# One decoder layer: the second batch's value products move from step 0 to steps 4 to 6, in place of constant products

## The edit

Batch 1's four value products leave step 0. One goes to the end of step 4, one to step 5, two to step 6. The constant products ahead of the k selections in steps 4 and 5 and the two each in steps 6 and 7 go; a constant product is put ahead of batch 1's q product in step 7. ScalarE copies batch 1's values in step 7 instead of step 0, behind the exponentials of unit 1 and the copy of that q, and ahead of the exponentials of unit 2. The wait for these copies stands ahead of the first product into `o_bank` in step 9 instead of ahead of the constants of step 6.

```diff
--- before.py
+++ after.py
@@ -59,7 +59,7 @@
 
 STATS_1 = 2
 
-FILLED = (6, 7)
+V1_AT = {4: (0,), 5: (1,), 6: (2, 3)}
 
 
 CHAIN = ("oT", "hT", "attn", "x2T", "router")
@@ -587,7 +587,7 @@
                         copy_q(1)
                     else:
                         empty(item)
-                if n == 0:
+                if n == max(V1_AT) + 1:
                     v_of(1)
                 if n == 37:
                     tanh_of(0)
@@ -1081,8 +1081,12 @@
                 g, cp = divmod(w, 2)
                 b, s = divmod(g, SETS)
                 pe.wait_ge(slot_act, taken_by_act(("half", 2 * w + 1, 1)))
-                if w % 4 == 0 and w and cc == 0:
-                    pe.wait_ge(o_moved, w // 4)
+                if w % 4 == 0 and cc == 0:
+                    if w:
+                        pe.wait_ge(o_moved, w // 4)
+                    else:
+                        pe.wait_ge(v_ready, 2)
                 for j in range(4):
                     last = nc.tensor.matmul(o_bank[32 * j:32 * j + 32, 0:T], v_aug[:, b, 2 * cp + cc, 4 * I_OF[s] + j, :],
                                             probs[:, w % 3, j, cc, :], start=(w % 4 == 0 and cc == 0),
@@ -1187,8 +1191,6 @@
                 kind, i = item
                 dst = take_slot(item)
                 if kind in ("k0", "k1"):
-                    if n > 3:
-                        keep_busy(dst, 1)
                     last = k_select_into(dst[:, :], int(kind == "k1"), i)
                 elif kind == "q0":
                     last = q_select_into(dst[:, 0:T], 0, i)
@@ -1198,6 +1200,7 @@
                 elif kind == "x1T":
                     last = x1_transposed_into(dst, 1)
                 elif kind == "q1":
+                    keep_busy(dst, 1)
                     last = q_proj_into(dst, 1)
                 last.then_inc(slot_full, 1)
 
@@ -1209,19 +1212,14 @@
                     scores_t(unit_of(n))
                 for item in SIDE.get(n, ()):
                     side(n, item)
-                if n == 0:
-                    v_proj(1, range(SC))
+                if n in V1_AT:
+                    v_proj(1, V1_AT[n])
                 if n == CHAIN_AT[0][2]:
 
                     attn_out(0)
                 for g in range(B * SETS):
                     if n == max_step(g):
                         max_rows(g)
-                if n in FILLED:
-                    if n == FILLED[0]:
-
-                        pe.wait_ge(v_ready, 2)
-                    keep_busy(o_bank, 2)
                 if n == FIRST_EXPERT - 1:
                     for part in EARLY_UP[n]:
                         up(*part)
```

## The computation

```python
x = layernorm(x + where(kept(x), x[:, ::-1], 0))   # the 128 rows with the highest router value are kept
q, k, v = x @ Wq + bq, ctx @ Wk + bk, ctx @ Wv + bv    # for each of 16 heads
x = layernorm(x + concat(softmax(q @ k.T / sqrt(8)) @ v) @ Wo + bo)
x = layernorm(x + ffn_shared(x) + sum_over_top2(prob[e] * ffn[e](x)))   # ffn: (silu(x Wg) * (x Wu)) Wd
```

## Baseline

| What | Before |
|---|---|
| median of 3 runs | 121.56 us (121.53 to 121.62) |
| the profiled execution's own time | 121.71 us |
| its span in the trace | 120.0 us |
| TensorE busy | 111.8 us (93%) |
| VectorE busy | 91.9 us (77%) |
| ScalarE busy | 73.7 us (61%) |
| GpSimd busy | 51.2 us (43%) |
| TensorE in the chain that ended last | 80% of the span |
| TensorE's granted clock, mean | 0.995 of full speed |

### Its profile

One profiled execution on the slowest core, in us unless ns is written; L12 is line 12 of the kernel. 1 busy time (PEld: TensorE's weight loads), 2 busy tenths in 40 slices (PEclk: granted clock), 3 DMA queues, 4 the chain that ended last, 5 costly groups with the idle time before them and its releaser, 6 DMA issues.

```text
span 120.0 us, 2670 instructions
## 1 busy us (share of the span) xinstructions
PE 111.8 (93%) x972; PEld 84.9 (71%) x972; DVE 91.9 (77%) x194; ACT 73.7 (61%) x161; POOL 51.2 (43%) x105
## 2 busy tenths in 40 slices
PE   5998899899999999999999999999999999999920
PEld 5965565576555545555555577999999999999920
DVE  6599969867778998988944357975996799965672
ACT  0967568587789998988787563445465524645200
POOL 7852260708988959568502000222433204422211
PEclk9999999999999999999999999999999999999997
DMA  1847698000000000000000000000000000100001
GB/s 38 251 149 280 172 425 347 12 0 0 0 5 5 0 0 5 0 0 0 5 0 0 0 5 0 0 0 5 0 0 0 3 0 8 44 0 0 5 0 44
DMA packets 2877, 5.43 MB, mean 45 GB/s; under 512 B 432, under 2 KB 2224, under 8 KB 2480
## 3 DMA queue, kind: packets, MB, share of 16 engines
q1 hardware_dynamic: 2000, 4.40, 10.3%
q10 hardware_dynamic: 864, 0.85, 2.2%
HBM read 4.99 MB, written 0.26 MB: 44 GB/s over the span
## 4 chain that ended last, share of the span: by engine, by line
PE 80%; issue 5%; DVE 5%; DMA 4%; ACT 2%; POOL 1%; POOLq 1%; SPq 0%; DVEq 0%
PE ring L1163 21%; PE o_bank L1087 15%; PE e_bank L1180 11%; PE ring L1029 9%; PE e_bank L1063 8%; DMA flip_sb<-x_flip_dram 4%; PE e_bank L946 2%; PE e_bank L1072 2%; PE e_bank L951 2%; DVE junk L680 1%; PE e_bank L947 1%; PE e_bank L1075 1%; PE e_bank L1124 1%; PE e_bank L929 1%; PE e_bank L1107 1%
## 5 line engine op out<-in xcount | busy, mean ns | idle before, releaser
L879 DVE TENSOR_REDUCE neg_max<-ring 128x2 f32<-128x1024 f32 x32 | 38.0, 1222 | 6.4 <-PE ring L1029 6.3
L516 ACT ACTIVATE probs<-e_bank 128x512 f32<-128x512 f32 x64 | 34.2, 596 | 8.1 <-PE e_bank L1063 7.5
L409 POOL TENSOR_TENSOR x<-x,scaled 128x256 f32<-128x256 f32 x14 | 10.4, 743 | 30.3 <-ACT scaled L560 17.9
L1087 PE MATMUL o_bank<-probs,v_aug 128*32 128x256 f32 x256 | 20.2, 391 | 0.0
L1063 PE MATMUL e_bank<-q_max,k_band 32*128 32x256 f32 x128 | 19.0, 326 | 0.3 <-ACT q_max L507 0.3
L1180 PE MATMUL e_bank<-wd_sb,ctx_sb 128*128 128x128 f32 x140 | 18.3, 274 | 0.0
L1180 PEld LDWEIGHTS e_bank<-wd_sb,ctx_sb 128*128 128x128 f32 x140 | 17.0, 191 | 0.0
L1029 PE MATMUL ring<-k_band,q_band 32*128 32x512 f32 x64 | 15.9, 493 | 0.3 <-ACT k_band L451 0.2
L821 DVE SCALAR_TENSOR_TENSOR silu<-tanh_sb,ring 128x512 f32<-128x512 f32 x18 | 12.3, 685 | 4.7 <-ACT tanh_sb L544 4.5
L829 DVE TENSOR_TENSOR ctx_sb<-ring,silu 128x512 f32<-128x512 f32 x18 | 12.5, 692 | 3.6 <-PE e_bank L1180 3.2
L560 ACT ACTIVATE scaled<-e_bank,weight 128x128 f32<-128x128 f32 x24 | 7.5, 365 | 11.8 <-PE e_bank L1180 11.8
(11 more groups left out here) (168 smaller groups left out, 200.7 us busy)
## 6 DMA issues: line engine op xcount, KB each, us to landing
wg_sb<-w_gate_dram SPq DMA_DIRECT2D x1, 1152.0 KB, 5.0
wu_sb<-w_up_dram SPq DMA_DIRECT2D x1, 1152.0 KB, 9.0
wd_sb<-w_down_dram SPq DMA_DIRECT2D x1, 1152.0 KB, 11.3
ctx_sb<-ctx_t_dram ACTq DMA_DIRECT2D x2, 256.0 KB, 5.4
flip_sb<-x_flip_dram SPq DMA_DIRECT2D x2, 128.0 KB, 5.2
x_sb<-x_rows_dram ACTq DMA_DIRECT2D x1, 128.0 KB, 4.2
x_sb<-x_rows_dram SPq DMA_DIRECT2D x1, 128.0 KB, 5.1
out_dram<-x SPq DMA_DIRECT2D x1, 128.0 KB, 1.8
```

The lines of the kernel that those rows point to most:

```text
L409: nc.gpsimd.tensor_tensor(x2_b, x2_b, scaled[:, m % 2, :], ALU.add).then_inc(added, 1)
L516: nc.scalar.activation(probs[:, w % 3, 2 * jp + half, :, :], src[:, :].rearrange("p (c t) -> p c t", c=2), ACT.Exp, scale=SCALE).then_inc( ...
L879: nc.vector.tensor_reduce(neg_max[:, g, t, 2 * jp:2 * jp + 2], ring[n % 2][:, :, :], AX.X, ALU.max, negate=True).then_inc(maxima, 1)
L1087: last = nc.tensor.matmul(o_bank[32 * j:32 * j + 32, 0:T], v_aug[:, b, 2 * cp + cc, 4 * I_OF[s] + j, :], probs[:, w % 3, j, cc, :], start= ...
```

## Expected

The prediction took TensorE to bound the chain of waits almost wholly: 0.89 + 0.22 = 1.11 us saved, less 0.2 to 0.4 us given back, a gain of about 0.8 us: 120.75 us, range 120.4 to 121.4 us.

## On the chip

Run time went down by 0.75%.

The changed kernel takes 120.53 us (median of 4 runs, 120.49 to 121.07) against 121.55 us before. The ratio is 0.9925, 95% interval 0.9906 to 0.9944: faster by about 1.0 us, inside the stated range.

The account below looks back on a forecast made before the run.

Parts of the forecast that it names:

- Step 0, 0.89 us of TensorE's time: Step 0 loses four value products, which stand in the chain of waits on TensorE: 0.89 us saved.
- In steps 4 to 6 four value products of the same size replace four constants, which is no gain: In steps 4 to 6, four value products take the place of four equally long constant products: no gain.
- Step 7, one constant product fewer, 0.22 us: Step 7 loses two constant products and gets one, which saves 0.22 us on TensorE.
- Part of it comes back in steps 7 to 9: In steps 7 to 9, later q and ScalarE's moved value copies give back 0.2 to 0.4 us of 1.11.
- The first reason: In step 7, the constant ahead of batch 1's q delays that product and GpSimd's split of q by 0.22 us.
- The second: ScalarE's value copies, about 0.65 us, precede unit 2's exponentials, where 0.48 us was idle; step 9's q selection waited for those.
- The clock: TensorE idles in steps 8 and 9, its clock halves for some 3 us: 122.3 us; slower by over 0.2%: 0.09.

## Looking back

### Why the prediction was right, and which of its steps were not

The main cause is step 0. Batch 1's four value products stood there in the chain of waits with 0.89 us of TensorE's time. With them gone, step 1's scores start 0.89 us earlier, which is most of the 1.02 us between the medians. With four constant products put in their place, and all else as changed, step 1's scores start 0.88 us later again, the last scaling of the output rows 0.82 us later, and the time was 121.52 us against 121.56 us before.

The prediction forecast a gain of about 0.8 us. Measured were 1.02 us between the medians, and 1.08 us in the profiled executions. There, as in all that follows, starts are counted from the start of step 0's scores, and the end is the last scaling. Taken step by step:

- **Step 0, 0.89 us of TensorE's time: right.** The trace gives 0.89, to the hundredth.
- **"In steps 4 to 6 four value products of the same size replace four constants, which is no gain": wrong.** The constants stood ahead of the k selections in steps 4 and 5, the value products stand behind them. ScalarE waits for step 5's selection, and unit 0's transposed scores in step 6 wait for ScalarE: 0.96 us of the chain of waits before the change lie there on ScalarE, though the prediction took that chain to run almost wholly along TensorE. Those transposed scores start 1.13 us earlier, 0.24 more than step 0 explains. With the value products of steps 4 and 5 put ahead of the selections they start 0.24 us later, and the end is 0.21 later. The number of products was counted, not which of them somebody waited behind.
- **Step 7, one constant product fewer, 0.22 us: the size right, the path wrong.** Step 8's scores gain 0.22 us more (1.35 in all), but step 9's q selection waits for GpSimd's split of batch 1's q, and that for ScalarE's exponentials of unit 1 and the copy of that q. Before the change, too, the selection started 0.14 us after the split's end, as it does now. The saving became idle time: TensorE's products now stand still for 0.41 us ahead of that selection, against 0.11. Two constant products added in step 8 filled it at no cost: 120.44 us, and the selection at 14.16 us in both.
- **"Part of it comes back in steps 7 to 9", 0.2 to 0.4 us: far too large, and one of its two reasons is worth nothing.** The gain does shrink, from 1.35 us at step 8's scores to 1.06 at step 9's selection. But 0.22 of that is the saving of step 7, which never was on the path; only 0.07 us are given back. The first reason, the constant ahead of batch 1's q, accounts for most of them: without it the selection starts 0.05 us earlier, not 0.22, because the q copy stands behind the exponentials of unit 1 in any case. The second, ScalarE's value copies, accounts for none: with them one step later, unit 2's exponentials start 0.21 us earlier and the selection no earlier (14.18 against 14.16).

So two terms failed and nearly cancelled, which was luck: 0.24 us of order in step 5 left out, 0.22 us in step 7 counted and lost. The third, 0.2 to 0.4 us given back, was 0.07, and so the gain came out above 0.8 us. The selection at step 9 gained 0.89 + 0.24 - 0.07 = 1.06 us, and the end gained 1.08.

The clock was the risk on the other side: half of it for some 3 us, 122.3 us. It didn't happen in the four runs of the change. In one of four runs of the changed kernel without the constant ahead of batch 1's q it fell to half for 16.5 us and cost 6.2 us: such a fall can come, and at far more than the price that was named. Four runs of each don't show whether that constant holds the clock.

Unit 2's exponentials start at 13.15 us with the value copies ahead of them and at 12.94 us without, though they need nothing from the copies. The Trainium skill, "Perfetto Trace Analysis", section "Per-instruction lifecycle: what the profiler-reported window actually captures", says that ScalarE, VectorE and GpSimd take their instructions strictly first in, first out, while TensorE's queue can pull weight loads ahead of running products. The trace agrees for ScalarE, with these 0.21 us.

The busy share of TensorE's products was 93% before and after, with 1.0 us between them. The same page of the Trainium skill, section "Identifying the Most-Contended Engine", says that this share is not a good measure of how close a kernel is to its roofline, the limit that the hardware sets. The trace agrees in so far as the share did not move with the time.

### What to carry to other kernels

Real work can take the place of filler products, and the gain is its old place, if that was on the chain (0.89 us here). Put the filler or the moved work behind what another engine waits for, not ahead of it: one product of about 0.22 us was worth 0.21 to 0.24 us by its place alone. Here the chain of waits of the kernel before showed that place, as a piece on another engine (0.96 us on ScalarE in step 6). Before a saved product is counted, the chain is followed to the next wait: ahead of a wait that another engine sets, 0.22 us saved were worth nothing and 0.45 us added cost nothing.

### What the runs showed that was not expected

- The opening varies from execution to execution, by as much as the effects under study: step 0's scores started between 13.27 and 13.77 us in the seven traces, though no edit acts ahead of them. Counted from those scores, the traces agree to about 0.02 us where the kernels do the same. The medians of runs didn't part 0.2 us; the traces did.
- The granted clock can stay at 0.50 while TensorE is nearly always busy: in the one run in which it fell (the change without the constant product ahead of batch 1's q), TensorE's products were busy for 16.45 of the 16.5 us at half. In the 2.5 us ahead of the fall they had been busy for 2.18, in the like stretch of the change, 25.0 to 27.4 us, for 2.03 of 2.4 with no fall. What let it fall in that run isn't settled.
